# Last layer's routing: another order of the shared steps, the count and the token lists

## The diff under test

TensorE counts ahead of `s_fold(1)` instead of behind it. In the order of TensorE, `s_fold(5)`, `s_make(7)`, `s_fold(6)` and `s_fold(7)` stand behind the last list step. ScalarE scales the one-hot tiles in three groups (0; 1 to 3; 4 to 7) between `hidden` 3, 4, 5 and 6. VectorE adds the first half of the shared sum to `X` after it has written `tok` instead of ahead of it. The branch `GLU` is another layer's and keeps its order.

```diff
@@ TensorE
                     s_make(0)
-                    for q in range(2):
-                        s_make(q + 1)
-                        s_fold(q)
+                    s_make(1)
+                    s_fold(0)
+                    s_make(2)
                     count()
+                    s_fold(1)
                     place()
                     s_make(3)
+                    row()
                     s_fold(2)
-                    row()
                     list_tokens(0)
                     s_make(4)
+                    s_fold(3)
                     list_tokens(1)
-                    s_fold(3)
+                    s_make(5)
                     list_tokens(2)
-                    s_make(5)
                     list_tokens(3)
                     s_fold(4)
                     list_tokens(4)
+                    list_tokens(5)
                     s_make(6)
-                    list_tokens(5)
+                    list_tokens(6)
+                    list_tokens(7)
                     s_fold(5)
-                    list_tokens(6)
                     s_make(7)
-                    list_tokens(7)
                     s_fold(6)
                     s_fold(7)
@@ ScalarE
                     scale_tiles(0)
                     hidden(4)
-                    scale_tiles(1)
-                    scale_tiles(2)
+                    for s in range(1, 4):
+                        scale_tiles(s)
                     hidden(5)
-                    scale_tiles(3)
-                    scale_tiles(4)
+                    for s in range(4, STEPS):
+                        scale_tiles(s)
                     hidden(6)
-                    scale_tiles(5)
-                    scale_tiles(6)
                     hidden(7)
-                    scale_tiles(7)
@@ VectorE
-                for t in range(NT // 2):
+                for t in range(NT // 2 if GLU else 0):
                     dve.wait_ge(s_folded, SQ // 2)
                     nc.vector.tensor_tensor(G.X[:, t, :], G.X[:, t, :], so_ps[...], ALU.add).then_inc(s_added, 1)
                 dve.wait_ge(listed, STEPS)
                 link(nc.vector.tensor_scalar(free[:], tok_ps, 0.0, away[:, 0:1], ALU.is_equal, ALU.mult))
                 nc.vector.scalar_tensor_tensor(out=tok[:], in0=tok_ps, ...).then_inc(tok_ready, 1)
+                for t in range(0 if GLU else NT // 2):
+                    dve.wait_ge(s_folded, SQ // 2)
+                    nc.vector.tensor_tensor(G.X[:, t, :], G.X[:, t, :], so_ps[...], ALU.add).then_inc(s_added, 1)
                 for t in range(NT // 2, NT):
                     dve.wait_ge(s_folded, SQ)
```

More of the change, by code:

```diff
@@ L2377, in _ @@
                                                op0=ALU.add, op1=ALU.add).then_inc(tok_ready, 1)
+                for t in range(0 if GLU else NT // 2):
+                    dve.wait_ge(s_folded, SQ // 2)
+                    nc.vector.tensor_tensor(G.X[:, t, :], G.X[:, t, :], so_ps[:, t // 2, (t % 2) * D:(t % 2 + 1) * D], ALU.add).then_inc(s_added, 1)
                 for t in range(NT // 2, NT):
```

## The program it belongs to

```python
def relu2(x):
    r = jax.nn.relu(x)
    return r * r

shared = einsum('ti,ih->th', relu2(einsum('th,hi->ti', x2d, w_up_shared)), w_down_shared)   # 512 hidden
route_w = _route(x2d, gate_w, gate_bias)          # (1024, 64), six weights in each row
h = einsum('th,ehi->tei', x2d, w1_experts)        # 128 hidden in each expert
a = relu2(h) * route_w[:, :, None]
routed = einsum('tei,eih->th', a, w2_experts)
return (shared + routed).reshape(orig_shape)
```

## Where the time went without the edit

| | |
|---|---|
| time, median of 3 runs | 1100.84 us (1100.36 to 1102.83) |
| the profiled execution's own time | 1103.35 us |
| its span in the profile | 1101.5 us |
| mean granted TensorE clock | 0.921 of full speed |
| TensorE matmuls busy | 905.3 us, 82% of the span |
| VectorE busy | 612.6 us, 56% |
| ScalarE busy | 362.0 us, 33% |
| GpSimd busy | 371.2 us, 34% |

### One profiled run, no edit

One profiled execution on the slowest core, in us unless ns is written; L12 is line 12 of the kernel. 1 busy time (PEld: TensorE's weight loads), 2 busy tenths in 40 slices (PEclk: granted clock), 3 DMA queues, 4 the chain that ended last, 5 costly groups with the idle time before them and its releaser, 6 DMA issues. The chain is left out here.

```text
span 1101.5 us, 16444 instructions
## 1 busy us (share of the span) xinstructions
PE 905.3 (82%) x5415; PEld 575.8 (52%) x5434; DVE 612.6 (56%) x1328; ACT 362.0 (33%) x793; POOL 371.2 (34%) x451
## 2 busy tenths in 40 slices
PE   5899886999997678988999898996999777999500
PEld 3555443565564565655577454444567545777300
DVE  5778534576679653463675301112788653777533
ACT  2555441323321343542333311221333233665200
POOL 2145551122223373230043133002133205777276
PEclk9999988999999799996999899997999898999855
DMA  8000006110000200006000795768420353666343
GB/s 292 2 1 1 1 0 224 42 57 19 1 1 0 67 1 1 1 24 235 1 1 1 296 366 178 289 232 282 197 110 1 115 229 91 199 200 201 111 125 112
DMA packets 40497, 118.59 MB, mean 108 GB/s; under 512 B 7648, under 2 KB 25888, under 8 KB 37856
## 3 DMA queue, kind: packets, MB, share of 16 engines
q1 hardware_dynamic: 29168, 77.03, 19.4%
q0 software_dynamic: 7104, 19.41, 6.6%
q10 hardware_dynamic: 4144, 21.12, 4.8%
HBM read 102.32 MB, written 15.20 MB: 107 GB/s over the span
## 5 line engine op out<-in xcount | busy, mean ns | idle before, releaser
L1994 POOL DMA_INDIRECT g_pairs<-xd,moe_tok x80 | 78.4, 980 | 68.0 <-DVE moe_tok L2376 42.2
L1636 PE MATMUL fold_q_ps<-L1q_XT,L1q_M 128*128 128x512 f32 x192 | 92.7, 612 | 5.1 <-ACT fold_ab L1687 3.6
L1748 DVE TENSOR_TENSOR g_pairs<-fold_q_ps,L1q_tab 128x512 f32<-128x512 f32 x96 | 59.5, 682 | 40.9 <-PE fold_q_ps L1636 40.9
L2142 PE MATMUL moe_ps<-f_wb,moe_hT 128*64 x256 | 64.4, 382 | 1.1 <-ACT moe_hT L2272 0.8
L309 PE MATMUL L_u_ps<-L_wffn,L_fT 128*128 128x512 f32 x128 | 63.4, 632 | 0.0
L1789 POOL TENSOR_TENSOR fold_step<-fold_minus_q,fold_sc 128x512 bf16<-128x512 bf16 x12 | 13.8, 1154 | 141.4 <-DVE fold_minus_q L1770 141.4
L2000 POOL DMA_INDIRECT L3w_xn<-ys,moe_slot x48 | 45.4, 945 | 31.6 <-DMA ys<-g_pairs 17.3
L1636 PEld LDWEIGHTS fold_q_ps<-L1q_XT,L1q_M 128*128 128x128 f32 x192 | 35.2, 195 | 34.9 <-issue 34.6
L1029 POOL TENSOR_TENSOR lat_E<-lat_E,lat_total 128x1024 f32<-128x1024 f32 x14 | 26.7, 1908 | 74.6 <-DVE lat_total L1075 74.6
L2432 DVE SCALAR_TENSOR_TENSOR g_X<-L3w_xn,moe_weight,g_X 128x256 f32<-128x256 f32 x48 | 23.3, 485 | 40.6 <-DMA L3w_xn<-ys,moe_slot 40.6
L2127 PE MATMUL moe_ps<-L3w_XT,g_pairs 128*64 128x128 f32 x320 | 45.1, 286 | 0.0
(11 more groups left out here) (419 smaller groups left out, 2290.7 us busy)
## 6 DMA issues: line engine op xcount, KB each, us to landing
moe_wa_second<-in_L_wa SPq DMA_DIRECT2D x12, 1024.0 KB, 4.9
ys<-g_pairs SPq DMA_DIRECT2D x80, 128.0 KB
L2w_XT<-in_L_wb SPq DMA_DIRECT2D x12, 512.0 KB, 5.4
lat_more<-in_L_wa SPq DMA_DIRECT2D x6, 768.0 KB, 8.4
L3w_wa<-in_L_wa SPq DMA_DIRECT2D x6, 768.0 KB, 13.7
f_wb<-in_L_wb ACTq DMA_DIRECT2D x1, 4096.0 KB, 37.3
g_pairs<-in_L_wa SPq DMA_DIRECT2D x4, 768.0 KB, 9.5
fold_wa<-in_L_wa SPq DMA_DIRECT2D x3, 896.0 KB, 4.6
```

What stands on the lines that cost most here:

```text
L1636: mm = nc.tensor.matmul(q_ps[:, n % 2, x, :], F.M[:, g % 2, ic, x, c * P:(c + 1) * P], XT[:, ic, half * BANK:(half + 1) * BANK], start=ic ...
L1748: return nc.vector.tensor_tensor(dst.rearrange("p (b t) -> p b t", b=2), q_ps[:, p, x, :].rearrange("p (b t) -> p b t", b=2), F.tab[:, c, ...
L1994: nc.gpsimd.indirect_dma_start(out=x[:, n % R, :], out_offset=None, in_=xd, in_offset=bass.IndirectOffsetOnAxis(ap=tok[:, n:n + 1], axis=0 ...
L2142: nc.tensor.matmul(y_ps[0:SUB, n % 2, 0:D], hT[:, n % 2, c, 0:SUB], wb[:, bass.ds(experts[n], 1), c, :].rearrange("p e o -> p (e o)"), sta ...
```

## Measured

Faster: a run takes 0.86% less time than it did.

The kernel with the change took 1090.98 us (median of 20 runs), the kernel before 1100.48 us (20 runs beside them). The ratio is 0.9914, with a 95% interval of 0.9893 to 0.9935: 9.5 us shorter, between 7.2 and 11.8. The prediction was 1090.0 us.

The account below looks back on a forecast made before the run. The last layer's token lists were taken to gate the expert loop. Last list step 10.9 us sooner, loop start 10.5 us sooner, a quarter of a microsecond for the clock: 1100.84 - 10.8 = 1090.0 us, range 1086.5 to 1094.0.

Parts of the forecast that it names:

- Counting one fold sooner removes nothing: Ahead of the lists: the fold moved behind the count ends where it ended before, and the placing product waits for it.
- The lists' length: From first to last list step: 889.3 + 9.0 + 3.0 + 2.0 = 903.3 instead of 914.2, 10.9 us sooner.
- 9.0 us of shared steps on TensorE: Among the list steps: five shared steps left of seven, after one fold and one make move behind the lists.
- 3.0 of list steps: The list steps' own time on TensorE: eight of 0.38 us each, 3.0 us.
- 2.0 of waits: Among the list steps: all waits left once ScalarE's scalings are apart, allowed 2 us.
- the four shared steps behind the lists: TensorE behind the last list step: 7.2 us of work, ending near 910.3 with the wait for the square.
- a wait of 1.5 us for its square: At fold 7, behind the lists: TensorE waits about 1.5 us for the square it needs.
- the sums of the shared expert: Behind the shared steps: residual sums of 1.41 us, ending near 911.8.
- the fourth gathered tile: Gathers behind the lists, starting near 904.7: the fourth tile lands near 911.9, just meeting the sums.
- the loop start near 912.3: The expert loop's start, where sums and gathers meet: 10.5 us sooner, to reach the end nearly whole.
- a quarter of a microsecond for a steadier TensorE: TensorE's clock: steadier work may avoid the stretch at 0.66 granted clock, counted as a quarter of a microsecond.
- The rival: Nine shared steps from the first list step at 1.2 GHz, 14 us added, kernel 1104 us; chance of slower 0.02.

## Afterwards

### Why the prediction was right, and what in it was off

The forecast was 1090.0 us, 10.8 us shorter; 1090.98 us was measured, 9.5 us shorter (7.2 to 11.8).

**The main cause.** The token lists gated the gathers of the tiles' rows, and these gated the expert loop. In the profiled runs the lists' last product came 24.5 us after their first before the change and 13.3 us after it, 11.2 us sooner. The distances behind it stayed, but for the clock: the loop's first product follows the last list product by 9.08 and 9.10 us, and the end of the span follows the first gather of result rows by 64.42 us in both.

**What share each part has.** Counted from the shared expert's first product, the loop's first product came after 51.6 us before the change, 43.7 us with ScalarE's new order alone, and 40.6 us with the whole change. So about 8 of the 11 us go with scaling the one-hot tiles ahead of the next relu and square. Before, TensorE had stood idle for the scaled tiles in four pauses of 2.0 us among the list steps; with ScalarE's new order alone one such pause was left, which is 6.1 us less. Another 1.7 us are one fold of TensorE, and the list step ahead of it, that ran at a lower clock in the trace before and not in this one. The medians say less sharply the same: 5.3 us shorter (1.5 to 9.0) with ScalarE's order alone, 9.5 us with everything. The remaining 3 us come with TensorE's own order, with which VectorE's move of the first sums went along. TensorE's order cannot be run without ScalarE's: in ScalarE's old order the last scalings stand behind the squares of the very products that the new TensorE order puts behind the lists, so each would wait for the other. That is read from the two programs.

**Counting one fold sooner removes nothing.** This held. Alone it gave a ratio of 1.0002 (0.9973 to 1.0031); the change without it was 11 us shorter than before (7.7 to 14.5), no worse than with it. The fold that moved stands between the count and the placing product, and from the shared expert's first fold the first list step came 0.09 us later for it.

**The lists' length.** The forecast added 9.0 us of shared steps on TensorE, 3.0 of list steps and 2.0 of waits, 14.0 us from the start of the first list product to the end of the last; 13.7 were measured (889.99 to 903.69). The size is right, but the step behind it is only half right: it took TensorE's work as what holds the lists to their end. For the last four steps VectorE holds them, since it makes the two one-hot tensors of a step in 0.87 + 0.57 = 1.44 us, back to back. The waits came to 2.3 us, near the 2.0 allowed, but the forecast had allowed them for ScalarE; that they fit is luck in part. The run that moved two more shared steps, 3.6 us, from among the list steps to behind them showed what holds the lists: they spanned 13.4 us all the same, the loop started 4.8 us later behind them, and the time was 5.3 us shorter than before, not 9.5. Four steps behind the lists happen to fill the time of the gathers, and six overfill it. The Trainium skill, Vector Engine (DVE) Microarchitecture Reference, section 5.2, gives 1.0417 ns per column plus about 75 ns for an instruction behind another, measured with 32-bit integers. An estimate by it is 0.875 us for 768 columns and 0.575 us for 480; the trace, with 16-bit elements, agrees with 0.87 and 0.57.

**What meets at the loop's start.** The forecast gave the four shared steps behind the lists 7.2 us and the last fold a wait of 1.5 us for its square, 8.7 us together, yet let them end 7.0 us behind the lists. They took 6.97 us (903.69 to 910.66). The term of 1.5 us was nothing: the last two folds ran back to back from 907.21, and the square was ready at 908.50, ahead of the second. By its own terms the forecast's folds would have ended 1.7 us later, so two slips cancelled, which is luck. It had the sums of the shared expert end near 911.8, the fourth gathered tile near 911.9 and the loop start near 912.3. The sums ended at 912.12. The fourth gather was issued at 909.00; with the 2.85 us that the same gather took to its landing in the profile before, an estimate of its landing is 911.85. The two do meet, but the chain of waits ends with a third thing that the forecast had no term for: TensorE turns (transposes) the first four tiles behind its last fold, from 910.66 to 912.27, and the loop began at 912.41. All of this profile lies 0.7 us later than that before from the first list step on; counted from there, the loop began after 22.4 us, against 23.0 forecast.

**The clock.** The forecast counted a quarter of a microsecond for a steadier TensorE. In the profiled runs it was more. The loop was 2.5 us shorter, and the fold that took 3.52 us among the list steps before the change, instead of 1.97, had no counterpart. The forecast took this fold's 1.5 us as saved without a word, since it began from the measured end of the old lists and counted each new fold at 1.80 us. How much of all this is in the median stays open: the span fell by 13.0 us between the two profiled runs but the median by 9.5, and a second kernel with the lists as before (only the count moved) had the slow fold too but a loop 2.0 us shorter than the kernel before. The rival, a clock at 1.2 GHz all through the shared steps, did not come; between 880 and 1014 us the granted clock was 1.00.

**What was not tried.** VectorE's move of the first half of the sums behind the token numbers was not run alone. With ScalarE's new order alone the sums still stood ahead, at 905.98 us for 1.41 us, and VectorE then waited 1.17 us for the last list step; there they cost nothing. In the changed kernel VectorE ended its last one-hot tensor at 902.44 us and the last list product ended at 903.69, so an estimate is that the sums ahead would cost 0.2 us. Nor was the second scaling put ahead of the relu and square that still stand before it: from the first list step to the second, 4.2 us pass in the kernel before and in the changed one alike.

### What to carry to other kernels

Where a fast engine serves two chains in turn, look at the pauses of the engine that waits for it. Here scalings of 0.7 us stood behind a relu and a square of 1.2 us that nobody needed yet, and putting the scalings first took away three pauses of 2.0 us without an instruction less. Then put only as much work behind the gate (here the finished lists) as fills the latency that follows it, and ask which engine holds the gate once the pauses are gone, because from there on moving more work out of it costs time. Moving an instruction sooner is worth nothing where the next link of its chain stands behind the same work as before.

### What the runs showed of the hardware

TensorE's granted clock fell behind pauses, but not behind every one. With the change, TensorE had no pause of more than 1.1 us among the list steps and behind them, and stayed at 1.00 (2.4 GHz). With ScalarE's new order alone it was busy nearly back to back from 896 to 912.1 us, then paused 0.8 to 0.9 us for each of the first four gathered tiles, and ran at 0.51 (the 1.2 GHz level) from 915 to 920 us. With six steps behind the lists it paused 0.9 to 1.6 us ahead of each of the last four list steps, was busy 2.19 of the 5 us from 900 to 905 us, and had a granted clock of 0.50 there. Against this, the kernel before paused 2.0 us at 891.5 and 897.7 us and stayed at 1.00 from 880 to 905 us; only behind its third such pause did a fold take 3.52 us instead of 1.97. The Trainium skill, TensorE: Matmul & The Clock Gate, Part 1, says that the default state is throttled and that activity releases the throttle. These traces agree as to the release: with six steps behind the lists TensorE was busy throughout from 905 to 915 us, and the granted clock was 0.82 in the first half of that and 1.00 in the second.

The stretch ahead of the shared expert, which no kernel here changed, ended between 871.2 and 875.7 us in the six profiled runs. These 4.5 us are about half of the gain, which is why stages were compared from an instruction of their own and not by the span.
